# One-hot tiles of 64 columns for 128 edges each, and four adds per group, in a graph layer with eight relations

**Profile.** How to read it: one execution, slowest core, us unless ns; L and a number is a source line. 1 busy time by engine, 2 the same in 40 slices (tenths; PEclk the granted TensorE clock), 3 DMA queues, 4 the chain that set the end, 5 groups by cost and what they waited for, 6 DMA issues and landing times.

```text
span 2397.8 us, 39380 instructions
## 1 busy us (share of the span) xinstructions
PE 1754.1 (73%) x10848; PEld 1617.9 (67%) x10849; DVE 940.9 (39%) x1937; ACT 584.7 (24%) x852; POOL 1742.6 (73%) x1641
## 2 busy tenths in 40 slices
PE   1477877777877777778778887877867787787761
PEld 0367766677776777777677776776766777776760
DVE  6333433343343333433333343343334334334327
ACT  5221231123122222231123123122112312312220
POOL 2677777777777777777777777777777777777710
PEclk9689898989889998998789889898989888899985
DMA  7533333333333333333333333333333333333334
GB/s 249 169 106 102 106 105 103 102 107 104 103 105 105 107 103 104 107 105 103 102 106 106 101 107 104 104 104 102 103 97 108 101 103 105 105 105 103 105 108 137
DMA packets 126207, 264.48 MB, mean 110 GB/s; under 512 B 30132, under 2 KB 71436, under 8 KB 126176
## 3 DMA queue, kind: packets, MB, share of 16 engines
q0 software_dynamic: 79264, 218.32, 31.8%
q1 hardware_dynamic: 46911, 45.83, 6.1%
HBM read 244.79 MB, written 19.25 MB: 110 GB/s over the span
## 4 chain that ended last, share of the span: by engine, by line
POOL 67%; issue 21%; PE 7%; DVE 3%; DMA 1%; ACT 1%; ACTq 0%; DVEq 0%; POOLq 0%
POOL messages L393 67%; PE bank L626 3%; PE bank L646 1%; PE bank L674 1%; PE bank L665 1%; DVE acc L1099 1%; DMA messages<-in_x 1%; DMA normed_table<-closed 0%; ACT messages L465 0%; DVE routing L1061 0%; DVE routing L1063 0%; ACT hidden L520 0%; PE bank L717 0%; DVE hidden L741 0%; PE bank L649 0%
## 5 line engine op out<-in xcount | busy, mean ns | idle before, releaser
L393 POOL DMA_INDIRECT messages<-normed_table,gather_rows x1616 | 1728.6, 1070 | 547.3 <-issue 492.3
L626 PE MATMUL bank<-onehot,messages 128*128 128x128 f32 x6464 | 939.0, 308 | 486.8 <-issue 460.6
L626 PEld LDWEIGHTS bank<-onehot,messages 128*128 128x128 f32 x6464 | 889.7, 220 | 535.6 <-issue 530.7
L945 DVE SCALAR_TENSOR_TENSOR sums<-bank,regular,sums 128x256 f32 x808 | 390.7, 484 | 1122.4 <-PE bank L626 984.0
L646 PE MATMUL bank<-rel_sb,closed 128*128 128x256 f32 x1568 | 375.9, 401 | 0.5 <-issue 0.5
L646 PEld LDWEIGHTS bank<-rel_sb,closed 128*128 128x128 f32 x1568 | 318.9, 207 | 46.8 <-issue 0.7
L862 DVE TENSOR_TENSOR onehot<-iota,keys 128x1024 f32<-128x1024 f32 x203 | 248.9, 1226 | 127.6 <-issue 93.3
L510 ACT ACTIVATE deviation<-moments,eps 128x1 f32<-128x1 f32 x49 | 14.4, 294 | 979.0 <-DVE moments L975 979.0
L665 PE MATMUL bank<-normed_t,w_sb 128*128 128x128 f32 x1568 | 209.4, 298 | 0.6 <-ACT normed_t L513 0.6
L665 PEld LDWEIGHTS bank<-normed_t,w_sb 128*128 128x128 f32 x1568 | 208.3, 217 | 1.0 <-issue 1.0
L520 ACT ACTIVATE hidden<-bank,b_col 128x128 f32<-128x128 f32 x392 | 106.8, 384 | 407.8 <-PE bank L665 407.8
(11 more groups left out here) (149 smaller groups left out, 495.9 us busy)
## 6 DMA issues: line engine op xcount, KB each, us to landing
messages<-normed_table,gather_rows POOLq DMA_INDIRECT x1616
normed_x<-normed_table SPq DMA_DIRECT2D x49, 128.0 KB
residual<-resid SPq DMA_DIRECT2D x49, 128.0 KB, 2.0
x_block<-in_x SPq DMA_DIRECT2D x48, 128.0 KB
node_out<-acc SPq DMA_DIRECT2D x12, 512.0 KB
messages<-in_x POOLq DMA_DIRECT2D x6, 896.0 KB, 15.8
normed_table<-messages SPq DMA_DIRECT2D x6, 896.0 KB, 8.9
messages<-residual SPq DMA_DIRECT2D x6, 896.0 KB, 10.8
```

The costliest lines, as they stand in the source:

```text
L393: pool.indirect_dma_start(messages[0:EP, g % RING, j * D:(j + 1) * D], None, table, bass.IndirectOffsetOnAxis(ap=gather_rows[0:EP, g, j:j ...
L626: last = nc.tensor.matmul(banks[u][:, h * D + k * P:h * D + (k + 1) * P], messages[0:EP, slot, j * D + k * P:j * D + (k + 1) * P], onehot[ ...
L945: V.scalar_tensor_tensor(sums[:, :, bass.ds(to[h], W)], banks[u][:, h * D:(h + 1) * D].rearrange("p (n m) -> p n m", m=W), regular[:, 0:1] ...
```

**Timings so far.**

| | us |
|---|---|
| median of 3 runs | 2399.03 |
| lowest, highest | 2398.26, 2399.80 |
| profiled execution, its own time | 2399.74 |
| its span in the trace | 2397.8 |

**Computes.**

```python
# graph part, x is first layer-normalised
hx = jnp.einsum('ni,rio->rno', x, weight)          # 8 relations, 256 x 256 each
agg = jax.ops.segment_sum(hx[edge_type, src], dst, num_segments=num_nodes)
node_repr = agg * ALPHA ** 0.5 + h_bias + (x @ loop_weight) * (1 - ALPHA) ** 0.5
# feed-forward part, for the nodes whose router weight is among the top half
weights = x @ wr + br
h = gelu(sel @ w1 + b1);  y = (h @ w2 + b2) * w_sel   # 256 -> 1024 -> 256
out = x; out[sel_idx] += y
```

**Patch.** Each tile of 128 edges gets a window of its own, of `W = 8` destinations that begins at the tile's smallest destination, and a one-hot tile of `C = 64` columns, 8 destinations by 8 relations. A build compares 512 columns in place of 1,024. A matmul of the sums streams 64 columns in place of 128, there are as many as before, and no two accumulate. The bank of a group holds 4 windows by 2 feature halves by 64 columns, and VectorE adds them with four adds of 128x128 per group, each of which waits for the one before. A group's four places stand in two packed numbers, so there are two register loads per group. `OPEN` is 136 in place of 144, so what ScalarE clears is 128x2176 in place of 128x2304.

At the start, blocks and places are worked out for 128x16 tiles in `index_stage`; in place of two rows of smallest destinations (8 matmuls, L570), TensorE spreads four rows of finished numbers (16 matmuls), and `window_stage` is two copies.

```diff
-    GP = 2
-    EP = 128
-    GE = J * EP
+    GE = J * P
-    W = P // R
+    W = 8
+    C = R * W
-        onehot = sb("onehot", [P, SLOTS, J, P])
+        onehot = sb("onehot", [P, SLOTS, J, C])
...
             def sum_pair(i, u, turn, use):
-                    pe.wait_ge(sum_taken[u], 2 * i)
-                for h in range(GP):
+                    pe.wait_ge(sum_taken[u], J * i)
+                for j in range(J):
                     for k in range(KC):
-                        for e in range(J // GP):
-                            j = h * (J // GP) + e
-                            last = nc.tensor.matmul(banks[u][:, h * D + k * P:h * D + (k + 1) * P],
-                                                    messages[0:EP, slot, j * D + k * P:j * D + (k + 1) * P], onehot[0:EP, u, j, :],
-                                                    start=(e == 0), stop=(e == J // GP - 1))
+                        last = nc.tensor.matmul(banks[u][:, (j * KC + k) * C:(j * KC + k + 1) * C],
+                                                messages[:, slot, j * D + k * P:j * D + (k + 1) * P], onehot[:, u, j, :],
+                                                start=True, stop=True)
...
             def index_stage():
+                index(V.tensor_copy(first_i, tile_first))
+                index(V.tensor_scalar(block_i, first_i, P.bit_length() - 1, None, ALU.logical_shift_right))
+                index(V.tensor_scalar(first_i, first_i, P - 1, None, ALU.bitwise_and))
+                index(V.tensor_scalar(parity_i, block_i, 1, None, ALU.bitwise_and))
+                index(V.scalar_tensor_tensor(tile_first, parity_i, float(OPEN), first_i, ALU.mult, ALU.add))
+                index(V.tensor_copy(tile_block, block_i))
+                for q in range(2):
+                    V.scalar_tensor_tensor(spread_of[:, q, :], place[:, 2 * q + 1, :], 512.0, place[:, 2 * q, :],
+                                           ALU.mult, ALU.add).then_inc(windows_known, 1)
+                V.tensor_reduce(spread_of[:, 2, :], blocks_of, AX.X, ALU.min).then_inc(windows_known, 1)
+                V.tensor_reduce(spread_of[:, 3, :], blocks_of, AX.X, ALU.max).then_inc(windows_known, 1)
...
             def build(i, half):
-                V.tensor_tensor(onehot[0:EP, 2 * half:2 * half + 2, :, :].rearrange("p u j c -> p (u j) c"),
-                                iota0[0:EP, :].unsqueeze(1).broadcast_to([EP, 2 * J, P]),
-                                keys[0:EP, at, :].rearrange("p g j -> p (g j)").unsqueeze(2).broadcast_to([EP, 2 * J, P]),
+                V.tensor_tensor(onehot[:, 2 * half:2 * half + 2, :, :].rearrange("p u j c -> p (u j) c"),
+                                iota0[:, 0:C].unsqueeze(1).broadcast_to([P, 2 * J, C]),
+                                keys[:, at, :].rearrange("p g j -> p (g j)").unsqueeze(2).broadcast_to([P, 2 * J, C]),
...
             def add_pair(i, u):
-                packed = dve.value_load(position[0:1, at], min_val=0, max_val=512 * 512 - 1)
+                packed = [dve.value_load(position[0:1, q, at], min_val=0, max_val=512 * 512 - 1) for q in range(J // 2)]
-                for h in range(GP):
-                    if h:
-                        dve.wait_ge(sum_taken[u], 2 * i + 1)
-                    V.scalar_tensor_tensor(sums[:, :, bass.ds(to[h], W)],
-                                           banks[u][:, h * D:(h + 1) * D].rearrange("p (n m) -> p n m", m=W),
-                                           regular[:, 0:1], sums[:, :, bass.ds(to[h], W)],
+                for j in range(J):
+                    if j:
+                        dve.wait_ge(sum_taken[u], J * i + j)
+                    V.scalar_tensor_tensor(sums[:, :, bass.ds(to[j], W)],
+                                           banks[u][:, j * KC * C:(j + 1) * KC * C].rearrange("p (n m) -> p n m", m=W),
+                                           regular[:, 0:1], sums[:, :, bass.ds(to[j], W)],
                                            ALU.mult, ALU.add).then_inc(sum_taken[u], 1)
```

More of the change, by code:

```diff
@@ L769, in index_stage @@
                 index(V.tensor_tensor(last_tile, last_tile, dst_s[:, GT - 1, :], ALU.add))
-                dst_g, key_g, type_g = [a.rearrange("p t (h e) -> p (t h) e", h=GP) for a in (dst_s, key_s, type_s)]
-                first, span = (a[:, :, :].rearrange("p t h -> p (t h)") for a in (gmin, gspan))
-                whole = GP * (GT - 1)
-                index(V.tensor_reduce(first[:, 0:whole], dst_g[:, 0:whole, :], AX.X, ALU.min))
-                index(V.tensor_reduce(first[:, whole:], key_g[:, whole:, :], AX.X, ALU.min))
@@ L781, in index_stage @@
-                index(V.tensor_reduce(bad[:, :], span, AX.X, ALU.add))
+                dst_g, key_g, type_g = [a.rearrange("p t (j e) -> p (t j) e", j=J) for a in (dst_s, key_s, type_s)]
+                whole = J * (GT - 1)
+                index(V.tensor_reduce(tile_first[:, 0:whole], dst_g[:, 0:whole, :], AX.X, ALU.min))
+                index(V.tensor_reduce(tile_first[:, whole:], key_g[:, whole:, :], AX.X, ALU.min))
+                index(V.tensor_reduce(tile_span, dst_g, AX.X, ALU.max))
```

91 lines of the change are left out of this document (41 added, 50 removed).

**Effect.** New time over old: 0.9709, so faster.

The changed kernel takes 2331.34 us (median of 8 runs, 2326.96 to 2334.93) against 2400.32 us for the kernel before on the same chips (8 runs). The ratio is 0.9709, 95% interval 0.9697 to 0.9721: 69 us faster. The forecast was 2346 with a range of 2318 to 2376, so the direction holds and the time lies in the range, while the forecast gain of 54 us was too small by 15. The time is that of the first rival (2330, chance 0.20), in which 11 to 15 us of hold are left; it lies outside the band from 2338 to 2356 that went with the forecast.

A forecast was written before the change was run, and what follows sets the result against it. GpSimd's gathers were taken to bound the kernel. 2399.74 - 56 (shorter builds hold gathers less) + 2.0 (start) + 0.5 (end) = 2346.2 us, given as 2346, range 2318 to 2376.

The forecast's parts named there:

- the first rival: If builds mostly begin where they do now, 11 to 15 us of held gathers remain, 2330 us; chance 0.20.
- The bound: GpSimd's gathers, 93% of the span, set the pace and never wait; 0.3 us idle ahead of each.
- The hold: A gather meeting a build 0.13 us into its work stands until the build ends: 85 us over 203 builds.
- Rival 4: Something other than the build's length holds the gathers, so nothing is won: 2402 us; chance 0.03.
- The edge: A build starting up to some 0.05 us after a gather still holds it; longest is build length less 0.075.
- The starts: Where builds begin in a gather's 1.317 us: spread evenly, 0.145 us per build, 29 us of held gathers left.
- The bounds of 11 and 50 us: Held gathers left after sliding all builds' starts together by 0 to 1.3 us: between 11 and 50 us.
- The other holds: Gathers held beside VectorE's other instructions with two SBUF operands: 8 of the 93 us, no gain counted.
- Sums: TensorE's matmuls, half as wide and as many: 0 gain per matmul, worth nothing on the path except in the last group.
- Adds: VectorE's adds, 0.484 to 0.351 us each; 490 us more in all, covered by 984 us of waiting for TensorE.
- The third rival: TensorE becomes the bound at its lower clock, two rounds taking 45.8 us against GpSimd's 42.7: 2503 us; chance 0.05.
- Start and end: Before the first gather + 2.0 us (1.5 to 3); after the last gather + 0.5 us (- 1.5 to + 2.5).

The follow-up runs named there:

- the fill runs: Changed kernel with a scratch fill of 160 or 480 columns ahead of each build inside the loop: 2331.64 us and 2362.28 us.

**Why the prediction came out as it did.**

- **The bound.** GpSimd's gathers set the pace before and after, and their idle time did not move (492.3 and 492.2 us). This was right, and the table shows it for twelve kernels.
- **The hold.** That a build holds a gather from 0.13 us into its work to the build's end was read from four rows; the runs with the operand in PSUM show that it is the second SBUF operand, and not the build's length or its writing. The Trainium skill, "SBUF — State Buffer", section "Who interferes with whom", names that cause, and the trace agrees; the probe in the same section, in which a tensor_tensor did not stall a DMA, is not what this kernel shows (85 us of held gathers from 203 of them). Rival 4 falls. No gather with only adds beside it takes over 1.023 us in the changed kernel.
- **The size of the gain: the term that was mis-sized.** I left 29 us of hold to the builds, by starts spread evenly; 15.1 were left, and the forecast's price of 56 us became 69.5. Two errors add up.
  - *The edge, 8 us.* The longest hold was taken as the build's length less 0.075 us. With the measured edge it is the length less 0.175, and the same even spread gives (0.693 - 0.175) squared over 2 x 1.317, 0.102 us per build or 21 us. The rows of the kernel before could have shown it: the longest gather, 2.037 us, is held by 1.025, and 1.226 - 0.075 is 1.15. With the right edge the even spread gives 0.419 us per build there, against 0.42 measured. So the starts of the kernel before are no better than even, and the reason given for rival 1, that they are not even, was an effect of the wrong edge. The same error put the longest gather after the change at 1.63 us; it is 1.531.
  - *The starts, 6 us.* From 21 to 15.1 the starts fell better than evenly. The bounds of 11 and 50 us did hold. I feared that the adds would move the starts to worse places and took a slide of the old trace as the measure (30 to 45 us for 0.8 us). The run with four adds alone shows that they move them to better ones, 93 to 48. Sliding all starts of an old trace together is no forecast of where they end up: it missed in the fill runs as well. That the measured time is rival 1's is luck in this part, since nothing in the rows before told where the starts would go.
- **The other holds.** 4 us of them went too, which I had at zero.
- **The parts alone** change the held time by -57 (builds), -46 (adds) and +19 (matmuls), together -84, and the change by -73. They do not add up exactly; each part can move the starts that the others meet.
- **Sums.** No gain per matmul was right: 16 in 1.90 us at the full clock against 1.9. The clock went under 0.88, as said.
- **Adds.** The 0.351 us each were right. VectorE's own cost was mis-sized: between two groups I had 0.92 us with the second load, measured are 1.35, and the waiting for TensorE fell to 215 us where my sum left about 600. The path did not show it, since no gather waits for VectorE's adds. The third rival did not come true in the changed kernel: no gather waits for a sum. A bound by TensorE and VectorE came only when one build was moved behind a sum, at 2426 us, and by a loop of waits, not by either engine's work.
- **Start and end.** The start took 1.6 us more for 2.0, the end 2.0 more for 0.5; the last sum took 3.65 us at the lower clock for 3.75, and the feed-forward products behind it 5.1 us for 4.4, inside the range given.

**What to carry to other kernels.**

Where GpSimd issues indirect DMAs back to back, look at the spread of their durations, not at their mean: the median against the maximum, and what VectorE did at the long ones. An instruction of VectorE's with both operands in SBUF costs such a queue time by its length and by its start; shortening it helps, and taking one operand from PSUM removed the cost altogether here, with that part of the bank kept free of TensorE's results. When you estimate such a cost, check the longest hold of your formula against the longest one in the trace. And before work is added to an engine "with room", count its register loads: 984 us of waiting were 215 after the change, and 712 with one of the two loads left out. Nor does waiting left on VectorE make it safe to move a build behind a sum: a loop of waits can set the pace first.

**What the runs showed of the hardware.**

- The hold goes both ways. In the changed kernel 46 of 203 builds take over 0.72 us in place of 0.693, up to 0.766. They begin from 0.044 us ahead of a gather's recorded start to about as it starts, end at 0.72 us behind it, and the gather takes its plain 1.01 us; the build and the gather of 2211.01 above are one such pair. In the kernel before only 2 of 203 builds are over 1.24 us. So the one that comes first is served first, where a build must begin 0.045 us ahead of the gather's recorded start to be the first. The Trainium skill, "SBUF — State Buffer", section "Who interferes with whom", says that issue order decides who blocks, and these pairs agree.
- f32 matmuls of 64 columns behind weight loads of 128 columns run no faster than those of 128: 16 in 1.90 and 3.64 us at the two clocks (1.00 and 0.50 granted), against 1.87 and 3.75. In the run with nothing else changed in the loop the mean granted clock is 0.79 in place of 0.88.
- A load of a register from SBUF on VectorE takes 0.30 us by itself, and with the register work behind it the second load starts 0.72 us after the first. Between the adds of two groups stand 0.52 us in the kernel before, 0.65 with four adds and one load, and 1.35 with four adds and two loads.
